# Every projection as two products of at most 64 weight columns, on two column tiles of TensorE

### Which function is being tuned?

```python
# x: [32, 192, 56, 56] float32
x = x + cluster(group_norm(x))     # layer 0
x = x + attend(group_norm(x))      # layer 1

def cluster(x):                    # 8 heads of 32 channels, 2x2 folds of 28x28 pixels
    xq, val = conv1x1(x, W1, b1), conv1x1(x, Wv, bv)     # 192 -> 256 channels
    centers, center_values = pool2x2(xq), pool2x2(val)   # 4 centres a fold
    sim = sigmoid(beta + alpha * cosine(centers, xq))
    sim = sim * one_hot(argmax(sim over centres))
    agg = (sim @ val + center_values) / (count + 1)
    return conv1x1(sim.T @ agg, W2, b2)                  # 256 -> 192

def attend(x):                     # 6 heads of 32 channels, windows of 7x7
    q, k, v = conv1x1(x, qkv_w, qkv_b)                   # 192 -> 3 * 192
    attn = softmax(32**-0.5 * q . k[7x7 around the pixel] + bias_table)
    return conv1x1(attn @ v[7x7 around the pixel], proj_w, proj_b)
```

### What does the change do?

A helper `product` issues each projection as two matmuls with the same moving data: one with weight columns 0 to 63, one with the rest (64, 48 or 32 columns), into the matching partitions of the same bank. Both output projections now use 96 weight columns, where before one or both used 128, the excess filling partitions that nobody reads. Transposes, scores, the attention product and the small products are as before.

```diff
--- before.py
+++ after.py
@@ -1132,6 +1132,13 @@
         def _(pe):
             mm, mm_t = nc.tensor.matmul, nc.tensor.transpose
 
+            def product(out, weights, moving, start, stop, skip=False):
+                m = weights.shape[-1]
+                for lo in (0, 64):
+                    last = mm(out[lo:min(lo + 64, m)], weights[:, lo:min(lo + 64, m)], moving, start=start, stop=stop,
+                              skip_group_check=skip)
+                return last
+
             def warm(n):
 
                 for _ in range(n):
@@ -1161,16 +1168,16 @@
                     b, k = job[2:]
                     pe.wait_ge(s_xband.sem, s_xband.at(img, b + 1))
                     for t in range(2):
-                        last = mm(ps[:, 0:BAND], qk_s[:, t, 128 * k:128 * k + 128], xband[0:HC, (NBAND * img + b) % 2, t, :],
-                                  start=(t == 0), stop=(t == 1))
+                        last = product(ps[:, 0:BAND], qk_s[:, t, 128 * k:128 * k + 128],
+                                       xband[0:HC, (NBAND * img + b) % 2, t, :], t == 0, t == 1)
                 elif kind == "v":
                     b = job[2]
                     pe.wait_ge(s_xband.sem, s_xband.at(img, b + 1))
                     for k in range(2):
                         o, q = C * k, TOK * (2 * job[3] + k)
                         for t in range(2):
-                            last = mm(ps[0:TOK, o:o + C], xband[0:KP[t], (NBAND * img + b) % 2, t, q:q + TOK], vt_s[0:KP[t], t, :],
-                                      start=(t == 0), stop=(t == 1))
+                            last = product(ps[0:TOK, o:o + C], xband[0:KP[t], (NBAND * img + b) % 2, t, q:q + TOK],
+                                           vt_s[0:KP[t], t, :], t == 0, t == 1)
                 elif kind == "proj":
                     b, t = job[2:]
                     final = img == B - 1 and b == NBAND - 1
@@ -1180,12 +1187,10 @@
                         pe.wait_ge(s_on.sem, s_on.at(img, 3 * b + 1))
                         emptied(ORDERED[INDEX[other] - 3])
                         for u, tile in ((0, ps), (1, psX[INDEX[other] % 3])):
-                            mm(tile[:, 0:BAND], pt_s[:, 0, HC * u:HC * u + 128], ochan[:, 0, :], start=True, stop=False,
-                               skip_group_check=True)
+                            product(tile[:, 0:BAND], pt_s[:, 0, HC * u:HC * u + HC], ochan[:, 0, :], True, False, True)
                     pe.wait_ge(s_on.sem, s_on.at(img, 3 * (b + 1)))
                     for e in range(1 if final else 0, 2):
-                        last = mm(ps[:, 0:BAND], pt_s[:, e, HC * t:HC * t + 128], ochan[:, e, :], start=(e == 0), stop=(e == 1),
-                                  skip_group_check=final)
+                        last = product(ps[:, 0:BAND], pt_s[:, e, HC * t:HC * t + HC], ochan[:, e, :], e == 0, e == 1, final)
                 elif kind == "mean":
                     pe.wait_ge(s_sum.sem, s_sum.at(img, job[2] + 1))
                     mm(ps[0:HC, 0:2], g_s[:, :], ssum[:, :], start=True, stop=True)
@@ -1232,8 +1237,8 @@
                             warm(4)
                         emptied(("pixels", img))
                     for t in range(2):
-                        last = mm(ps[0:TOK, 0:D0 + HM], xtok[0:KP[t], c % 2, t, TOK * f:TOK * f + TOK],
-                                  wq[0:KP[t], t, f // 2, HM * (f % 2):HM * (f % 2) + D0 + HM], start=(t == 0), stop=(t == 1))
+                        last = product(ps[0:TOK, 0:D0 + HM], xtok[0:KP[t], c % 2, t, TOK * f:TOK * f + TOK],
+                                       wq[0:KP[t], t, f // 2, HM * (f % 2):HM * (f % 2) + D0 + HM], t == 0, t == 1)
                 elif kind == "tok":
                     c, h = job[2:]
                     for k in range(2):
@@ -1289,9 +1294,8 @@
                         emptied(("gout", img))
                         emptied(("simT", img, 1))
                     m = (4 if hf == 0 else 3) * TOK
-                    w = 128 if t == 0 else HC
-                    last = mm(ps[0:w, 0:m], gout[:, 2 * v + fc, HC * t:HC * t + w], simT[:, 4 * TOK * hf:4 * TOK * hf + m],
-                              start=True, stop=True)
+                    last = product(ps[0:HC, 0:m], gout[:, 2 * v + fc, HC * t:HC * t + HC],
+                                   simT[:, 4 * TOK * hf:4 * TOK * hf + m], True, True)
                 last.then_inc(s_job.sem, 1)
 
             def attend(img, step):
```

### Where does the old version spend its time?

One profiled execution on the slowest core, in us unless ns is written; L12 is line 12 of the kernel. 1 busy time (PEld: TensorE's weight loads), 2 busy tenths in 40 slices (PEclk: granted clock), 3 DMA queues, 4 the chain that ended last, 5 costly groups with the idle time before them and its releaser, 6 DMA issues.

```text
span 963.6 us, 28648 instructions; the slowest of 8 cores (956.9 to 963.6 us)
## 1 busy us (share of the span) xinstructions
PE 898.6 (93%) x10813; PEld 610.7 (63%) x10813; DVE 646.4 (67%) x2229; ACT 602.8 (63%) x1987; POOL 333.2 (35%) x244
## 2 busy tenths in 40 slices
PE   1989889999999999999999999999999999999987
PEld 1666656666665756676665656676766666666654
DVE  5565388656866688655776778856776766666653
ACT  4272386657667577566577768575676756666663
POOL 4140033367422022366732012354842103333332
PEclk9999899999999999999999999999999999999998
DMA  8113212130241322211213142302023040321211
GB/s 183 35 37 79 48 34 56 41 78 15 49 81 45 69 62 65 56 36 49 56 39 79 42 91 61 65 2 55 23 41 75 16 95 26 69 72 46 64 45 29
DMA packets 58863, 53.16 MB, mean 55 GB/s; under 512 B 10196, under 2 KB 55960, under 8 KB 58728
## 3 DMA queue, kind: packets, MB, share of 16 engines
q1 hardware_dynamic: 57380, 50.64, 23.1%
q10 hardware_dynamic: 1348, 0.71, 0.4%
HBM read 31.11 MB, written 20.28 MB: 53 GB/s over the span
## 4 chain that ended last, share of the span: by engine, by line
PE 73%; DVE 10%; ACT 6%; issue 6%; POOL 3%; DMA 1%; SPq 0%; POOLq 0%; ACTq 0%; DVEq 0%
PE bank L1354 13%; PE bank L1235 10%; PE bank L1340 10%; PE bank L1164 9%; PE bank L1187 8%; PE bank L1317 7%; PE bank L1172 7%; PE bank L1293 3%; ACT sq L686 2%; ACT prob L651 2%; DVE msc L830 2%; DVE prob L1093 2%; POOL prob L615 1%; PE bank L1262 1%; DVE psums L1000 1%
## 5 line engine op out<-in xcount | busy, mean ns | idle before, releaser
L651 ACT ACTIVATE prob<-msc,nmx 128x196 f32<-128x196 f32 x588 | 263.2, 450 | 21.3 <-DVE nmx L830 11.9
L615 POOL TENSOR_TENSOR prob<-prob,rden 128x784 f32<-128x784 f32 x85 | 126.9, 1493 | 372.8 <-DVE rden L1088 372.8
L660 ACT ACTIVATE probT<-bank 112x512 f32<-112x512 f32 x211 | 125.1, 593 | 192.8 <-PE bank L1354 192.5
L830 DVE CUSTOM_DVE_ANT_0 msc<-bank,bmask 128x196 f32<-128x196 f32 x588 | 177.0, 356 | 63.7 <-PE bank L1340 61.0
L1354 PE MATMUL bank<-id_s,prob 128*112 128x128 f32 x1176 | 182.2, 280 | 17.4 <-POOL prob L615 9.9
L1354 PEld LDWEIGHTS bank<-id_s,prob 128*112 128x112 f32 x1176 | 126.6, 133 | 74.2 <-issue 43.7
L583 POOL TENSOR_TENSOR nrm<-nrm,nhalf 112x16 f32<-112x16 f32 x46 | 134.3, 2932 | 61.3 <-DVE nrm L1017 61.3
L1164 PE MATMUL bank<-xband,qk_s 96*128 96x448 f32 x336 | 139.6, 541 | 0.3 <-DVE kpad L913 0.3
L1340 PE MATMUL bank<-kpad,qwin 32*64 32x196 f32 x2352 | 132.9, 337 | 1.1 <-DVE kpad L906 0.8
L1235 PE MATMUL bank<-wq,xtok 97*112 97x288 f32 x448 | 121.1, 409 | 3.5 <-ACT qwin L705 1.6
L651 ACT ACTIVATION_READ_ACCUMULATOR prob<-msc,nmx 128x1 f32 x588 | 112.6, 191 | 0.0
(11 more groups left out here) (141 smaller groups left out, 1076.7 us busy)
## 6 DMA issues: line engine op xcount, KB each, us to landing
vring<-value_map SPq DMA_DIRECT2D x256, 73.5 KB
value_map<-vst SPq DMA_DIRECT2D x56, 168.0 KB
out<-xbuf SPq DMA_DIRECT2D x56, 168.0 KB, 2.0
xbuf<-in_x SPq DMA_DIRECT2D x12, 672.0 KB, 6.0
xbuf<-in_x SPq DMA_DIRECT2D x4, 336.0 KB, 7.5
mask_scratch<-in_table SPq DMA_DIRECT2D x48, 1.5 KB
wq<-in_w1t ACTq DMA_DIRECT2D x2, 192.0 KB
mask_scratch<-bmask SPq DMA_DIRECT2D x1, 294.0 KB
```

The costliest lines, as they stand in the source:

```text
L615: nc.gpsimd.tensor_tensor(four, four, rden[:, k % 2, :, None].broadcast_to([128, 4, NK]), ALU.mult)\
L651: last = nc.scalar.activation(prob[:, n % PROBS, j, 0:NK], msc[:, n % SCORED, j, :], ACT.Exp, bias=nmx[:, n % SCORED, j:j + 1], scale=-1.0 ...
L660: nc.scalar.activation(probT[:, d % 2, 0:m], turned_bank(img, d)[0:KA, 0:m], ACT.Copy).then_inc(s_trs[d % 2].sem, 1)
L830: last = nc.vector.tensor_tensor_reduce(out=msc[:, n % SCORED, j, :], in0=psS[j][:, NK * (n % 2):NK * (n % 2) + NK], in1=bmask[:, pair, :] ...
```

### What were the times without the change?

| what | value |
|---|---|
| median of 3 runs | 962.91 us (962.05 to 963.64) |
| span of the profiled execution, slowest core | 963.6 us (cores: 956.9 to 963.6) |
| mean granted TensorE clock of that core | 0.989 |
| TensorE matmuls busy | 898.6 us (93%), 10813 records |
| TensorE weight loads busy | 610.7 us (63%) |
| VectorE busy | 646.4 us (67%) |
| ScalarE busy | 602.8 us (63%) |
| GpSimd busy | 333.2 us (35%) |
| share of the chain that ended last | TensorE 73%, VectorE 10%, ScalarE 6%, issue 6%, GpSimd 3% |

### What was expected?

TensorE was taken to bound the kernel, busy 93% of the span. Changes of the array's shape add 55 us, less 10 us swallowed by waits: 963 + 45 = 1008 us, range 976 to 1036.

### Faster or slower?

Slower: a run takes 20.2% more time than it did.

The changed kernel took 1157.76 us (median of 4 runs, 1156.8 to 1159.77), the one before 963.27 us. The ratio is 1.202, with a 95% interval of 1.2005 to 1.2041. The forecast was 1008 us, and its range ended at 1036 us. Executions in which one die showed a lower granted clock than the other are left out of every time here: one of the kernel before (1003.93 us) and one of the last experiment (1293.39 us). Repeated beside the experiments, the kernel before took 963.2 us (median of six).

The account below looks back on a forecast made before the run.

Parts of the forecast that it names:

- The halves of a product can stream side by side: Split products: halves run at once at undivided pace, as four aggregation records on column tiles do (41 ns each, 163 alone).
- two halves should then take what one product takes now: Split products: no less time than whole ones, as 377 ns for 448 columns is pure streaming with the weight load hidden.
- A change of the array's shape costs 0.14 us: Between whole-array transposes and split products, and ahead of scores: about 0.14 us a change, mean of 0.08, 0.17 and 0.16.
- 390 such changes, 55 us, of which 10 are swallowed: 45 us: 372 products in some 260 blocks give 390 changes, 55 us; TensorE's present waits swallow 10 us, leaving 45 us added.
- Nothing is removed: On TensorE: splitting the products takes away no time; it only adds changes of the array's shape.
- The forecast's other side: Changes between whole array and half-width tiles cost nothing, 96-column outputs shorten loads: about 961 us; faster given 0.06.

Follow-up runs that it names:

- the last experiment: The kernel before with only queries and keys issued as three products of 64, 32 and 32 weight columns; 1136.27 us in one execution, against 963.2 us.

### Why was the prediction wrong?

The forecast was 1008 us; the kernel took 1157.76 us, 194.5 us more than before. The prediction said slower for a reason that is real but makes about 35 us of it, and missed the one that made most of the loss.

**The main cause.** The helper cuts 96 output columns into 64 and 32. In no block of the traces did a column tile of 64 weight columns and one of 32 run together (3.53 us for 8 records in the changed kernel, 3.54 us for 12 in the last experiment), and each change from one width to the other cost about 0.13 us on top (0.87 to 0.90 us a pair, of which 0.755 is streaming). One output product of the attention went from 1.60 us ahead of the scores to 3.53 us ahead of transposes: eight records of 448 columns one after another are 8 x 0.377 = 3.02 us, and four changes make up the rest. With both halves of the outputs 64 columns wide (and 32 columns of their weights cleared once) the kernel took 998.2 us: 159.5 of the 194.5 us came from the unlike widths. With the outputs in three tiles of 32 it took 1000.8 us, so a narrow tile is no hindrance by itself; and with only queries and keys of the old kernel cut into 64, 32 and 32, it took 1136.3 us, so neither the 128 rows nor the output projection is needed for the effect. The kernel with like halves, 998.2 us, lies in the forecast's range of 976 to 1036 us: without the unlike widths the rest of the sum would have held.

**"The halves of a product can stream side by side", and "two halves should then take what one product takes now".** This is the step that failed, for the 120 output products. The trace of the kernel before showed records of one width running together, four of 32 columns: 41 ns from one start to the next on average, where one alone would take 163. The prediction carried that over to all five kinds of product without looking at what widths the new code makes. It held, nearly, for queries and keys (64 and 64: a block takes 1.65 us, against 1.51), for features (64 and 48: busy 122.8 us against 121.1) and for values (the same widths: busy 86.7 us against 85.6). It failed for the outputs (64 and 32): the attention's are busy 202.0 us instead of 96.3, the clustering's 103.3 instead of 49.5. The diff said `min(lo + 64, m)` with m = 96, so the remainder of 32 columns was in plain sight.

The weight loads show the same: in the changed kernel the 32-column weights of an output product are loaded only at 689.01, 0.89 us after the block's start at 688.12, when both 64-column records have streamed. With like widths, the four loads that open a block, two for each tile, all start and end within 0.2 us of its start at 579.13. What in TensorE keeps the unlike widths apart is not shown.

**"A change of the array's shape costs 0.14 us."** Right. With the outputs whole and the rest split, a step with two split query and key blocks takes 4.47 us where it took 4.02, and has three more changes: 0.15 us each. They sit around the products, since the transposes next to them keep their 112 weight columns: the four transposes ahead of a split block take 0.58 us instead of 0.44 or 0.48, and the split block ahead of transposes 1.65 instead of 1.51. Over the whole trace with like halves (medians, from one start to the next) the price has two parts. The last record ahead of a change holds the next one back by 0.09 us: 0.47 us instead of 0.376 for 448 columns, 0.20 instead of 0.11 for a transpose. Behind the change the first pair of halves takes 0.42 us instead of 0.375, so 0.05 us more. Together that is 0.14 us.

**"390 such changes, 55 us, of which 10 are swallowed: 45 us."** The first two terms were right, the third was mis-sized. Sort the matmul records of the traces by start, and count a change wherever the number of rows or of weight columns moves between the classes up to 32, up to 64 and above. The classes are this count's own, and the traces bear them out for the forms that are frequent there: from 112 weight columns to 96, 97 or 128 nothing is held back (a transpose is followed after 0.11 us by a whole product of any kind), nor from 48 to 64 (with like halves, a pair of features records of 288 columns is followed by the next after 0.235 us, a whole record before by the next after 0.242); from 96 rows to 32, both at 64 weight columns, the next start comes after 0.47 us instead of 0.376. No record has 33 to 83 rows. The kernel before makes 469 changes, the one with like halves everywhere (the outputs padded to 128 columns) 862, so 393 more, or 55 us at 0.14 us. That kernel is only 35.0 us slower than before, so about 20 us were swallowed, twice the 10 forecast. Of these, 7 us are idle time of TensorE (65.0 us within the span before, 57.8 after). Its busy time rose by 42.9 us (898.6 to 941.5) and not by 55, so some 12 us seem to lie in waits that count as busy: a 448-column record is given 0.54 us in the trace, while the next one can start after 0.376, and a wait shorter than the difference leaves no idle time. The clustering's output shows such a wait: a whole block of two records between transposes took 0.94 us, where 2 x 0.376 are 0.75, and in like halves, with a change behind it, 0.90 us. What it waited for, and where the rest of the 12 us lay, is not shown.

**"Nothing is removed."** Right for the time of the kernel: no split form was faster than the whole one (996.5 us with the outputs whole and the rest split, 963.2 us with nothing split). The whole query and key products already streamed without a gap, 377 ns for 448 columns, with their later weight loads beside them (0.19 us each, at 576.65 and 577.02 in a block of the kernel before that began at 576.26).

**The forecast's other side**, that the changes of shape cost nothing and 96 columns instead of 128 save loads, found no support. Its reason, that a half starts as soon as its own columns are free, was the author's supposition, and the traces do not show it: with like halves, both halves of a block start 7 ns apart (median), 0.20 us after the start of the last transpose, where a whole product started after 0.11. With widths alike the changes cost 35.0 us, and the shorter loads (163 ns for 96 columns, 191 ns for 128, in the clustering's output of the kernel before) brought nothing visible: with the outputs at 96 columns in three like tiles the kernel was not faster (1000.8 us) than with them padded to 128 (998.2 us).

What stays open: with the outputs whole the kernel took 996.5 us, and with them split into like halves 998.2 us, only 1.7 us more for 120 further split products, while the other 252 cost 33.3 us. Part of the answer is in the counts: with the outputs whole there are already 319 changes more than before, as a whole product next to split ones is itself a change of shape (a whole output product ahead of split features lasts 0.47 us at its last record, ahead of whole ones 0.376), and splitting the outputs too adds only 74. At 0.14 us these would be 10 us. The clustering's 64 output products cost nothing by being split (busy 49.3 us in like halves, 49.5 whole); the rest was not followed further.

### What carries over to other kernels?

When products are put on column tiles to run together, give all of them one width and pad or recut the remainder: 64 and 32 took twice the time of 64 and 64, or of 32, 32 and 32 (3.53 us against 1.66 and 1.63). Splitting a product that already uses the whole width gained nothing here, as a pair of tiles streamed no faster than the whole (448 columns every 0.376 us in both); it only added a change of shape wherever a neighbour stayed whole, 0.14 to 0.15 us each, of which waits nearby swallowed a part (about 20 of 55 us here). Before carrying a concurrency from one place of a trace to another, compare the forms in the rows (rows x weight columns), remainders included.

### What did the runs show of the hardware that was not expected?

- A tile of 64 columns and one of 32 excluded each other in time: 3.53 us for 8 records of 448 columns, against 1.66 us at 64 and 64.
- A half of 48 columns ran beside one of 64 (features: 122.8 us busy for 896 records, 121.1 for 448 whole ones), and one of 32 did not (the attention's output: 202.0 us for 448 records, 96.3 for 224 whole ones), so what counts is not that the numbers of columns are equal.
- Three tiles of 32 columns over 128 rows streamed 12 records of 448 columns in 1.63 us, in step with a split in two (1.66 us).
- Weight loads of a tile of the same width were issued while records still stream (at 579.56 and 579.94 in a block that began at 579.13); those of another width waited (until 689.01 in a block that began at 688.12).
- A change of the array's shape showed mostly at the record ahead of it: 448 columns were followed after 0.47 us instead of 0.376, a transpose of 128 after 0.20 instead of 0.11.
